# Local attention's TensorE loop turned so that it begins at the transposes of the exponentials

## The edit

The scores and the key and value projections that follow them become one function, `lead`; `slot` on TensorE begins with the transposes of the exponentials. In the loop, `lead` for the next slot stands at the end of each slot, and the first three calls of it stand ahead of the loop. The order of TensorE's operations is the same; the loop's head lies 18 instructions later in it, and `HEAD` goes from 23 to 41. The other engines get an empty `lead`, and their programs stay as they are.

```diff
-HEAD = 23
+HEAD = 41
...
-            def tiles(eng, begin, slot, stage, prep, scores=lambda b, t, n: None, head=None):
+            def tiles(eng, begin, slot, stage, prep, lead=lambda front, back, order: None, head=None):
+
+                def turn(g, j):
+                    front = (g, j + 2) if j < 2 else (g + 1, j - 2)
+                    mid = (g, j + 1) if j < 3 else (g + 1, 0)
+                    return front + (g * NT + j + 2,), mid + (g * NT + j + 1,), (g, j, g * NT + j)
...
                 begin()
+                lead((0, 0, 0), None, 1)
                 slot((0, 0, 0), None, None, 1)
+                lead((0, 1, 1), None, 2)
                 slot((0, 1, 1), (0, 0, 0), None, 2)
-                scores(0, 0, 0)
+                lead(turn(0, 0)[0], turn(0, 0)[2], 3)
                 with loop(eng, 0, B - 1, head) as g:
                     for j in range(NT):
...
+                        slot(*turn(g, j), 3)
                         if j == 0:
                             stage(g + 1)
                         if j == 1:
                             prep(g + 1)
-                        scores(*mid, g * NT + j + 1)
-                g = B - 1
+                        after = turn(g, j + 1) if j < 3 else turn(g + 1, 0)
+                        lead(after[0], after[2], 3)
...
-                    def scores(b, t, n):
...
-                    def slot(front, mid, back, order):
+                    def lead(front, back, order):
...
+                        if back:
+                            pe.wait_ge(s_qte, n)
+                            pe.wait_ge(s_kte, n)
...
                         if front:
                             if ft == 0:
                                 pe.wait_ge(s_xe, l * B + fb + 1)
...
                             ins.then_inc(s_v, 1)
+
+                    def slot(front, mid, back, order):
...
                         if back:
                             for c in range(2):
                                 pe.wait_ge(s_ex, 2 * n - 1 + c)
...
-                    tiles(pe, begin, slot, lambda b: None, prep, scores, HEAD)
+                    tiles(pe, begin, slot, lambda b: None, prep, lead, HEAD)
```

More of the change, by code:

```diff
@@ L988, in program, with last @@
             block = phase(ctx)
-            def tiles(eng, begin, slot, stage, prep, scores=lambda b, t, n: None, head=None):
+            def tiles(eng, begin, slot, stage, prep, lead=lambda front, back, order: None, head=None):
[3 more added lines that the diff above has]
+                    return front + (g * NT + j + 2,), mid + (g * NT + j + 1,), (g, j, g * NT + j)
+                def last(j):
+                    front, mid, back = turn(B - 1, j)
+                    return front if j < 2 else None, mid if j < 3 else None, back
                 begin()
+                lead((0, 0, 0), None, 1)
                 slot((0, 0, 0), None, None, 1)
+                lead((0, 1, 1), None, 2)
                 slot((0, 1, 1), (0, 0, 0), None, 2)
-                scores(0, 0, 0)
+                lead(turn(0, 0)[0], turn(0, 0)[2], 3)
                 with loop(eng, 0, B - 1, head) as g:
                     for j in range(NT):
-                        front = (g, j + 2) if j < 2 else (g + 1, j - 2)
-                        mid = (g, j + 1) if j < 3 else (g + 1, 0)
-                        slot(front + (g * NT + j + 2,), mid + (g * NT + j + 1,), (g, j, g * NT + j), 3)
+                        slot(*turn(g, j), 3)
                         if j == 0:
@@ L1004, in tiles @@
                             prep(g + 1)
-                        scores(*mid, g * NT + j + 1)
-                g = B - 1
+                        after = turn(g, j + 1) if j < 3 else turn(g + 1, 0)
+                        lead(after[0], after[2], 3)
                 for j in range(NT):
-                    slot((g, j + 2, g * NT + j + 2) if j < 2 else None, (g, j + 1, g * NT + j + 1) if j < 3 else None, (g, j, g * NT + j), 3)
+                    slot(*last(j), 3)
                     if j < 3:
-                        scores(g, j + 1, g * NT + j + 1)
+                        lead(last(j + 1)[0], last(j + 1)[2], 3)
             def ahead(eng, ready, layer):
@@ L1191, in slot @@
                             rows = xsT[0][:, XO - 1 + ft * P:XO - 1 + ft * P + P]
-                        if mid:
-                            mb, mt, nm = mid
-                            nm, mq = l * TILES + nm + 1, mt % 2
                         if back:
                             b, t, n = back
-                            n, q = l * TILES + n + 1, t % 2
+                            n = l * TILES + n + 1
+                        if back:
+                            pe.wait_ge(s_qte, n)
+                            pe.wait_ge(s_kte, n)
+                            for a in range(2):
+                                pe.matmul(banks(S_BANK[a]), identb[:, :], winb[:, 0 if t else 1, :].unsqueeze(1).to_broadcast([P, H // 2, 2 * WIN]),
+                                          start=True, stop=False)
+                            for i in range(H // 2):
+                                for a in range(2):
+                                    r = slice(a * DH, a * DH + DH)
+                                    for w in range(NW):
+                                        k0 = t * P + WIN * w
+                                        ins = pe.matmul(banks(S_BANK[a])[WIN * w:WIN * w + WIN, i * 2 * WIN:(i + 1) * 2 * WIN],
+                                                        qT[r, i, WIN * w:WIN * w + WIN], kT[r, i, k0:k0 + 2 * WIN],
+                                                        start=False, stop=(i == H // 2 - 1))
+                                    if i == H // 2 - 1:
+                                        ins.then_inc(s_so, 1)
                         if front:
@@ L1218, in slot @@
                             ins.then_inc(s_v, 1)
+                    def slot(front, mid, back, order):
+                        if front:
+                            fb, ft, nf = front
+                            nf = l * TILES + nf + 1
+                            rows = xsT[0][:, XO - 1 + ft * P:XO - 1 + ft * P + P]
+                        if mid:
+                            mb, mt, nm = mid
+                            nm, mq = l * TILES + nm + 1, mt % 2
+                        if back:
+                            b, t, n = back
+                            n, q = l * TILES + n + 1, t % 2
                         if back:
```

## The program it belongs to

```python
def local_attention(q, k, v):        # 16 heads of 64, windows of 32
    ...
    sim = jnp.einsum('bhwie,bhwje->bhwij', bq, bk2) * QK_SCALE
    sim = jnp.where(mask, -jnp.finfo(sim.dtype).max, sim)
    attn = jax.nn.softmax(sim, -1)
    out = jnp.einsum('bhwij,bhwje->bhwie', attn, bv2)
    return out.reshape(b, h, n, d)

def attn_layer(x, Wqkv, qs, ksc, Wo):
    q, k, v = jnp.split(x @ Wqkv, 3, -1)
    ...                              # l2norm, scales, rotary
    return local_attention(q, k, v) ... @ Wo

for i in range(DEPTH):               # DEPTH = 6
    x = attn_layer(shift_tokens(x), ...) + x
    x = ffn_layer(shift_tokens(x), ...) + x
```

## Baseline

| | before |
|---|---|
| median of three runs | 5288.02 us |
| the profiled execution | 5284.67 us |
| its span | 5282.9 us |
| mean granted clock of TensorE | 0.911 |
| TensorE matmul busy | 4393.2 us (83%) |
| VectorE busy | 3444.4 us (65%) |
| ScalarE busy | 2413.4 us (46%) |
| GpSimd busy | 2446.8 us (46%) |

### Profiler output for the unedited kernel

How to read it: one execution, slowest core, us unless ns; L and a number is a source line. 1 busy time by engine, 2 the same in 40 slices (tenths; PEclk the granted TensorE clock), 3 DMA queues, 4 the chain that set the end, 5 groups by cost and what they waited for, 6 DMA issues and landing times. The chain is left out here.

```text
span 5282.9 us, 166221 instructions
## 1 busy us (share of the span) xinstructions
PE 4393.2 (83%) x69377; PEld 2783.1 (53%) x69377; DVE 3444.4 (65%) x5635; ACT 2413.4 (46%) x3236; POOL 2446.8 (46%) x3490
## 2 busy tenths in 40 slices
PE   3556548888799988999889998899988999889997
PEld 2333312322466655666556665566655666556664
DVE  6655656666477756777567775677756777467775
ACT  3434425556344443444444454444534445344453
POOL 1000021110567735666257772666726777176670
PEclk8788868888899999999899999999989999899998
DMA  0000011110222212222122221222202222022220
GB/s 28 0 0 0 0 35 41 44 48 30 65 71 71 71 42 57 71 71 71 34 61 70 69 74 31 67 71 71 70 26 73 70 68 74 25 71 71 71 69 17
DMA packets 187582, 273.42 MB, mean 52 GB/s; under 512 B 39248, under 2 KB 81616, under 8 KB 186192
## 3 DMA queue, kind: packets, MB, share of 16 engines
q1 hardware_dynamic: 186960, 263.67, 18.8%
HBM read 39.25 MB, written 8.39 MB: 9 GB/s over the span
## 5 line engine op out<-in xcount | busy, mean ns | idle before, releaser
L1331 ACT ACTIVATE ls_r<-PS 128x1024 f32<-128x1024 f32 x192 | 196.5, 1023 | 1065.6 <-PE PS L1209 1065.6
L1410 DVE TENSOR_TENSOR ls_a<-PS,TC 128x1024 f32<-128x1024 f32 x384 | 467.9, 1220 | 327.4 <-ACT ls_r L1331 326.7
L1209 PE MATMUL PS<-WQ,ls_xsT 128*128 128x512 f32 x768 | 458.0, 727 | 158.3 <-issue 146.2
L1110 POOL TENSOR_TENSOR ls_a<-ls_a,ls_q 128x1024 f32<-128x1024 f32 x192 | 453.1, 2360 | 241.9 <-DVE ls_q L1415 241.9
L1420 DVE TENSOR_REDUCE ls_ss<-ls_r 128x16 f32<-128x1024 f32 x384 | 466.4, 1214 | 94.2 <-ACT ls_r L1356 94.2
L1415 DVE TENSOR_TENSOR ls_q<-PS,TS 128x512 f32<-128x512 f32 x768 | 491.6, 682 | 0.0
L1130 POOL TENSOR_TENSOR ls_a<-ls_a,ls_q 128x1024 f32<-128x1024 f32 x192 | 454.8, 2369 | 0.0
L1266 PE MATMUL PS<-WO,ls_r 128*128 128x128 f32 x3072 | 404.1, 286 | 58.3 <-ACT ls_r L1359 58.3
L864 DVE TENSOR_REDUCE mxs<-PS 128x2 f32<-128x1024 f32 x256 | 307.6, 1221 | 215.2 <-PE PS L739 213.3
L1266 PEld LDWEIGHTS PS<-WO,ls_r 128*128 128x128 f32 x3072 | 367.0, 196 | 104.9 <-ACT ls_r L1359 104.9
L1217 PE MATMUL PS<-WQ,ls_xsT 128*128 128x512 f32 x768 | 394.7, 639 | 20.9 <-DVE ls_a L1410 20.9
(11 more groups left out here) (238 smaller groups left out, 8865.5 us busy)
## 6 DMA issues: line engine op xcount, KB each, us to landing
ls_vb<-ls_vt SPq DMA_DIRECT2D x1152, 130.0 KB
ls_vb<-ls_vt SPq DMA_DIRECT2D x672, 65.0 KB
ls_xs<-XL SPq DMA_DIRECT2D x42, 256.0 KB, 3.9
QT<-scratch SPq DMA_DIRECT2D x288, 32.0 KB
KT<-scratch SPq DMA_DIRECT2D x288, 32.0 KB
WQ<-wqkv SPq DMA_DIRECT2D x6, 1536.0 KB, 6.7
ls_vb<-ls_vz SPq DMA_DIRECT2D x96, 65.0 KB
scratch<-QP SPq DMA_DIRECT2D x24, 128.0 KB, 1.8
```

Of the source, the lines that this page charges most:

```text
L1110: pool.tensor_tensor(a4[:, 1], a4[:, 1], b4[:, 1], ALU.add).then_inc(s_ck, 1)
L1209: ins = pe.matmul(banks(K_BANK + c), rows, WQ[:, INNER + c * 512:INNER + c * 512 + 512], start=True, stop=True)
L1410: nc.vector.tensor_tensor(v4(A[fq])[:, a], src, tab, ALU.mult).then_inc(done, 1)
```

## Timing with the edit

The kernel now needs 3.8% less time.

The change brought 5081.69 us (median of four runs, 5078.93 to 5087.48) against 5288.63 us; the ratio is 0.9617, 95% interval 0.9582 to 0.9652. (The rows before the prediction that are headed as of the third layer are of the second: local attention enters its first layer near 1365 us and its second near 2012 us.)

The account below looks back on a forecast made before the run. TensorE was taken to set the pace in local attention. Of at most 42 x (3.52 + 1.68) = 218 us, some 4 us of 5.2 a turn, 168 us, were counted as saved, giving 5120 us, between 5060 and 5250.

Parts of the forecast that it names:

- TensorE's sequencer takes the branch while the projections still run: At the moved turn in local attention: sequencer assumed to branch and fetch while 3.70 us of long projections still run.
- The pause goes with the place of the turn: TensorE's standstill between scores and first key projection, 3.52 us a turn, 146.2 us in all, was to go.
- The slow projections go with the pause: Key and value projections behind the pause take 5.38 us against 3.70 inside the turn; 1.68 us for each of 42 entries.
- No new wait of size behind the new head: After the moved turn TensorE needs the exponentials, which came out just as the projections ended, so no sizeable new wait.
- 4 us of the 5.2 us a turn: Saving counted on at each turn of local attention's loop, from pause and slow projections together: 168 us in all.
- the 218 us: Saving if all of the pause and the slow projections went in local attention: 42 x (3.52 + 1.68) us.
- The 42 pauses: Entries of the local attention loop's head, six layers with seven turns, each counted with a 3.5 us pause.
- The other side: Pause stays and a second fetch behind the new head costs 42 x 1.3 = 55 us, 5343 us; slower by over 1%: 0.06.

## Looking back

### Why the prediction was right

Main cause: at each turn of its loop TensorE's jump back to the head takes about 3 us, TensorE stood still for some 3.5 us because of it, and the change put that time under work. Before, 146.2 us in all were lost ahead of the key projection; after, 1.8 us there and 0.5 us ahead of the new head. The jump itself is not shorter by much: the compare-and-branch that goes back took 2.9 to 3.9 us before and 2.5 to 3.3 us after. The runs order the pause by the work that stands ahead of the branch: 3.5 us behind the 128 short score matmuls, 3.0 us behind the 128 short matmuls of the weighted values, 1.5 us with the key projection's 1.96 us of long matmuls ahead of it, none with the 3.7 us of key and value projections.

*TensorE's sequencer takes the branch while the projections still run.* The prediction assumed it; the trace shows it. Before, the branch began 0.2 us ahead of the end of the scores (2107.2 against 2107.37 us). After, it began 0.2 us behind the start of the key projection (2072.4 against 2072.18 us), with eight long matmuls not yet done, and ended at 2075.4 us, 0.4 us before they did. So the cover is enough, with little to spare.

*The pause goes with the place of the turn.* Right, and the new slot of the head is not what made the gain. With the turn moved and the head left at slot 23 the kernel took 5088.61 us, within 0.2% of the kernel after; with the old order and the head at 41 it took 5324.4 us, more than before.

*The slow projections go with the pause.* Right, but the term was too small. 42 x 1.68 = 71 us were put on them, and 1.68 us came from one turn; over all turns the two projections lost 67.7 + 22.5 = 90.2 us (458.0 to 390.3 and 394.7 to 372.2). TensorE's busy time as a whole fell by 4393.2 - 4319.6 = 73.6 us, so 16.6 us came back in other matmuls; the query projection behind one loop's end, at a granted clock of 0.53, is one that the trace shows. The projections were slow because the granted clock behind the pause was 0.53; without a pause it is 1.00 throughout the turn. The Trainium skill (TensorE: Matmul & The Clock Gate, Part 1: The HAM clock gate) states two levels, 1.2 and 2.4 GHz; the granted clocks of 0.50 to 0.53 and of 1.00 that the traces show agree with it.

*No new wait of size behind the new head, since the exponentials are there in time.* Right: the wait for them ahead of the transposes is 32.4 us after and 31.8 before.

*4 us of the 5.2 us a turn would be saved, 168 us.* This term was too small. I kept back 1.2 us a turn without a row for it. Nearly all of the pause went, and the measured gain is 5288.63 - 5081.69 = 207 us, near the 218 us that the prediction gave as the most that could go. In the two profiled executions, 200.7 us apart, 144.4 us of pause and 73.6 us of busy time are 218.0 us, and 27.9 - 14.4 = 13.5 us came back in a longer wait ahead of the weighted values; some 4 us are in smaller waits. That these two parts come to the prediction's 218 again is partly luck: its 71 us for the projections stand against 90.2 lost and 16.6 regained.

*The 42 pauses.* The prediction counted 42 entries of the head. Six of them are the first entry in a layer, which no jump back leads to; the branch that enters the loop took 2.3 to 2.6 us there, and TensorE waited 2.5 to 2.8 us. The 36 others waited 3.1 to 4.2 us.

*The other side: code behind the new head wanted too soon, a second pause of 1.3 us at each turn, 55 us.* It did not come at the turns. The 13.5 us are of that kind, but stand elsewhere: after the last turn of a layer the loop is left, and the weighted values stop midway for 1.1 to 2.7 us, once in each of the six layers. Before the change the key and value projections stood between the loop's end and that point, and TensorE's timeline of the second layer shows no wait of over 0.3 us there. With the turn laid between the key and the value projection the stop is gone (none over 0.4 us). In the second layer's stop the instruction queue moves one block, so that the code behind the loop is late is likely, but not shown; with the old order and the head at slot 41 waits of up to 2.3 us stood ahead of weighted values too.

What the sequencer does in those 3 us is shown in part: it stands at the branch, and the instruction queue moves one block of 16 KB meanwhile, in the pause before and under the projections after. Whose code the block holds, the trace does not say. The Trainium skill (Runtime: NRT & Kernel Launch, Instruction fetch mechanics) says that TensorE's instruction memory holds 2048 instructions, that blocks of 256 (16 KiB) are loaded, and that a taken branch whose target lies outside the current window of two blocks waits for a load. A turn here has some 2560 matmuls and weight loads (1280 and 1277 in one turn's window), the instruction queue moved 9.31 MB in 568 packets, 16.4 KB each, and the branch that leaves the loop, which goes on with the next instruction, took 0.09 us; all three agree with it. The Trainium skill (TensorE: Matmul & The Clock Gate, the table at its head) gives TensorE's queue as 64 deep; no run here measured its depth, only that 3.7 us of issued long matmuls are enough.

### What to carry to other kernels

The turn of a long hardware loop can cost its engine a stall (3.1 to 4.2 us on TensorE here, with some 2560 instructions in the loop; the branches of ScalarE at the same loop took 0.05 us), and it can be put under work without changing the order of the work: rotate the loop so that the last operations ahead of the branch are few, long ones whose time covers the stall. Read the stall as idle time that is put down to issue ahead of the loop's first line, once for each turn, or as the length of the compare-and-branch on the loop's own line, and add what the operations behind it lose to a lowered clock. A rotation that leaves many short instructions ahead of the branch brings next to nothing: 0.24% here, where the good place brought 3.8%.

### What the runs showed that was not expected

- A pause of 1.50 us left the granted clock at 1.00; pauses of 2.53, 3.03 and 3.52 us were followed by 0.53, 0.50 and 0.53. With the turn between key and value projection the four matmuls of the value projection took 1.95 or 1.96 us behind every pause of 0.7 to 1.9 us in its trace, against 1.88 inside a turn. Not every long pause is followed by the lower clock: behind one of 3.51 us in the kernel before it stayed at 1.00. So the first 2 us that were covered brought some four fifths of what all 3.5 did: the kernel took 5118.57 us there, against 5288.63 before and 5081.69 with all covered. (The stop behind the loop is gone there too.)
- The slot of the head is not indifferent. In the old order slot 41 in place of 23 made the kernel slower by 0.75% (0.52 to 0.98), through 42 waits of 1.1 us each in the query projection (46.3 us), while the pauses at the turn came to 134.6 us and not 146.2; why, no run shows. With the turn moved, 23 and 41 took 5088.61 and 5081.69 us, and their ranges overlap.
